# The first half's routing one step sooner in the 16-head attention loop

## The chip, the cores and the metric

The kernel runs on one core of one Trainium2 chip. The metric is the device time of that core in microseconds, the median over several executions. The core has five engines that run their own instruction streams and wait for one another only through semaphores: PE (TensorE, matmuls and transposes), DVE (VectorE), ACT (ScalarE), POOL (GpSimd, which also issues the indirect DMAs here) and SP (SyncE, plain DMAs).

## The reference, cut to what matters

`x` is 32 sequences of 64 tokens with 128 numbers each, so 2048 tokens. Four layers follow, each an attention over a context and a feed-forward part, both gated and added to `x`. Layers 2 and 3 matter here:

```python
# attention of layers 2 and 3: 16 heads of 8 numbers
scores = einsum('bhnd,bhmd->bhnm', Q, K) * SCALE
out = softmax(scores) @ V ...
x = x + tanh(g_xattn[L]) * (out @ Wo + bo)

# feed-forward of layer 2 (layer 3: the same with an inner width of 352, weights are the raw top scores)
logits = layernorm(x) @ w_gate                  # 8 experts
top_logits, sel = top_k(logits, 2)
probs = softmax(top_logits)
y = (silu(xn @ w1[e]) * (xn @ w3[e])) @ w2[e]   # for the two chosen experts e
x = x + tanh(g_ffn[L]) * sum(probs * y)
```

## The kernel before, in words

**Tiles.** The tokens are 16 tiles of 128 rows. `x`, all 16 tiles, stays in on-chip memory.

**The attention loop** of layers 2 and 3 (`heads_tensor`, `heads_vector`, `heads_scalar`, `att_pool`) is a software pipeline that each engine has in its own program. It runs 24 steps, numbered 0 to 23 here. `at(d)` is tile "step minus d". In step s, PE does in this order: scores of tile s-3 (L772), the q and k projections of tile s-2 (L778, L779), its v projection (L785), the first half of the turning of the probabilities of tile s-4 (L762), the turning of the input of tile s-1 (L795), the output projection of tile s-6 (L799), the weighted values of tile s-5 (L810, L815), and the second half of the turning of tile s-4 (L762). ACT does the exponentials (L671) and the copies out of the accumulators. DVE does the maximum (L531) and its subtraction (L534) for tile s-3, the reciprocal of the sums of tile s-5 (L538), the product with it (L541), the adding of the output of tile s-6 to `x` (L435) and the statistics of tile s-7 (L581). POOL does the layernorm of the next input (L622), adds the bias (L414) and spreads the keys over the heads (`kx`, L417), without which PE can't begin the scores.

**Routing of the first half.** The feed-forward part sorts tokens by expert. For tiles 0 to 7 (the first half) this is woven into the same loop. `route_step` is the loop's step minus 10, so route step 5 is loop step 15, and route step 9 is loop step 19. Statistics are gathered for four tiles at a time (`aggregate_quad`, `quad_roots`, route steps 0 and 4). `norm_pair` (POOL, L1427) normalises a pair of tiles, `turn_pair` (PE, L1441) transposes it, `copy_pair` (ACT, L1446) copies it out. Then `route_logits` (PE, L1451), `copy_logits` (ACT, L1456), `choose_experts` (DVE, L1467 to L1479), `rank_rows` with `copy_count` (PE and ACT, L1489 to L1497) and `place_rows` (DVE, L1507 to L1535), which gives each token its two rows in a DRAM buffer sorted by expert (`slot`) and the expert of each block of 128 rows (`owner`).

**After the loop.** In `blocks_pool` POOL issues 16 indirect DMAs for the first half (L1795), once `slot` is there. Meanwhile DVE, PE and ACT do the routing of tiles 8 to 15 in their programs behind the loop (`blocks_vector`, `blocks_tensor`, `blocks_scalar`). In layer 3 PE also turns the weights of the last four experts there (`turn_expert`, L1667, L1669). Then 46 blocks of 128 rows run: SP loads the rows (L1772), PE turns them (L1695) and multiplies (L1714, L1724), ACT and DVE do the gating (L1652, L1561), POOL scatters the results (L1808) and between the first twelve of them puts the second half's remaining 12 scatters of rows. Block 0 needs all 16 scatters of the first half.

**What ties the steps.** All engines run in program order. `turn_pair` waits for its pair's `norm_pair`; `copy_pair` for `turn_pair`; the pair's accumulator bank is shared with the v projection, which waits for the pairs copied so far (`pairs_turned_until`).

Of the kernel before, what the change touches and what calls it, by code (L numbers as in the profile page):

```python
# [101 lines left out]
def build(nc, a, out):  # L102
    with ExitStack() as ctx:
# [297 lines left out]
        def att_pool(pool, A):  # L401

            def body(at):
                if (i := at(0)) is not None:

                    pool.wait_ge(roots_ready, A.L - 1)
                    free_again(pool, in_turned, A.base, i, 2)
                    norm_tile(pool, A.sub, i)
                if (i := at(2)) is not None:

                    r = i.par
                    pool.wait_ge(in_turned, A.base + i.t + 1)
                    pool.wait_ge(row_copied, A.L + 1)
                    pool.tensor_tensor(x[:, i.t, :], x[:, i.t, :], bias_row[:, :], ALU.add).then_inc(x_biased, 1)  # L414
                    pool.wait_ge(qk_copied, A.base + i.t + 1)
                    free_again(pool, scored, A.base, i, 2)
                    pool.tensor_tensor(kx[:, r, :, :, :],  # L417
                                       kT[:, r, :].rearrange("p (b k) -> p b k", b=2).unsqueeze(2).broadcast_to([P, 2, 4, LEN]),
                                       head_mask.unsqueeze(1).unsqueeze(3).broadcast_to([P, 2, 4, LEN]), ALU.mult).then_inc(k_spread, 1)
                if A.L == 3 and (i := at(4)) is not None:  # L420
                    if i.t < 4:
                        add_late(pool, BLOCK[2], i.t)
                    if i.t in (3, 5):
                        quad_roots(pool, (i.t + 1) // 2, (i.t + 3) // 2)
                step = route_step(at)
                if step in (0, 4):
                    quad_roots(pool, step // 4, 4 * BLOCK[A.L].n + step // 4 + 1)
                if step in (1, 2, 5, 6):
                    norm_pair(pool, BLOCK[A.L], (1, 2, 5, 6).index(step))
            tile_steps(pool, body, ATT_DEPTH)  # L430

        def add_output(dve, A, i):
# [91 lines left out]
        def heads_vector(dve, A):  # L524

            def body(at):
# [28 lines left out]
                step = route_step(at)  # L555
                if step in (0, 4):
                    aggregate_quad(dve, BLOCK[A.L], step // 4)
                if step == 8:
                    choose_experts(dve, BLOCK[A.L], 0)
                if step == 9:  # L560
                    place_rows(dve, BLOCK[A.L], 0)
            tile_steps(dve, body, ATT_DEPTH)

# [2 lines left out]
            return i.t if (i := at(10)) is not None else None  # L566

        def pairs_turned_until(step):
            return sum(step > s for s in (2, 3, 6, 7))

        ln_links = [0]

# [89 lines left out]
        def heads_scalar(act, A):  # L662

            def body(at):
# [25 lines left out]
                if (i := at(4)) is not None:  # L690
                    copy_probs(i, 1)
                step = route_step(at)
                if step in (2, 3, 6, 7):
                    copy_pair(act, BLOCK[A.L], (2, 3, 6, 7).index(step))
                if step == 8:
                    copy_logits(act, BLOCK[A.L], 0)
                if step == 9:
                    choice_weights(act, BLOCK[A.L], 0)
                    copy_count(act, BLOCK[A.L], 0)
                if A.L == 3 and step in (9, 10):  # L700
# [53 lines left out]
        def heads_tensor(pe, A):  # L754
# [3 lines left out]
            def body(at):  # L758
# [60 lines left out]
                    pe.wait_ge(p_copied_act, A.base2 + 2 * i.t + 1)  # L819
                    turn_probs(i, 1)  # L820
                step = route_step(at)
                if step in (2, 3, 6, 7):
                    pe.wait_ge(v_copied, A.base + min(step + 9, TILES))
                    turn_pair(pe, BLOCK[A.L], (2, 3, 6, 7).index(step))
                if step == 8:
                    pe.wait_ge(v_copied, A.base + TILES)
                    route_logits(pe, BLOCK[A.L], 0)
                if step == 9:
                    rank_rows(pe, BLOCK[A.L], 0)
                if A.L == 3 and step in (9, 10):  # L830
                    turn_expert(pe, step - 7)
# [1219 lines left out]
```

## Time and profile before

| | us |
|---|---|
| median of three executions | 772.24 |
| lowest, highest | 768.53, 773.16 |
| the profiled execution | 768.73 |
| its span in the trace | 766.5 |
| PE busy | 602.0 (79%) |
| VectorE busy | 548.1 (72%) |
| ScalarE busy | 409.8 (53%) |
| GpSimd busy | 303.1 (40%) |

The busy shares are means over stages that have different limits. Layer 2's attention loop stands at about 327 to 420 us of the span, its blocks from about 441 us on; layer 3's loop ends at about 623 us, and its blocks begin at about 647 us. Row starts below are microseconds from the span's start.

### The profile page before, as it was taken

To read this page: it belongs to the slowest core of one execution; us is meant where nothing else is said; L and a number is where in the kernel's file an instruction comes from. 1 tells how busy PE (TensorE), PEld (TensorE's weight loads), DVE (VectorE), ACT (ScalarE), POOL (GpSimd) and SP (SyncE) were. 2 spreads that over 40 slices of the span, in tenths; PEclk is the share of its full clock that TensorE was granted. 3 is DMA by queue.
4 is the path that set the end of the run, shared out by engine and by line. 5 is a ranking of instruction groups with operands and counts; after the bars stand their busy time and mean duration, and the time that the engine had idled before them with its cause. 6 is when DMAs were issued, how large, how long until landed. Compare 5 with 4: busy or idle time off the path is not lost.

```text
span 766.5 us, 19439 instructions
## 1 busy us (share of the span) xinstructions
PE 602.0 (79%) x5964; PEld 501.6 (65%) x5967; DVE 548.1 (72%) x2126; ACT 409.8 (53%) x1046; POOL 303.1 (40%) x357
## 2 busy tenths in 40 slices
PE   0882664886799999689995496897999867999990
PEld 0661223775698989557664395896667646999990
DVE  4798995788977777848888554786798863656671
ACT  0575782884244444256662174674766524777650
POOL 3802461000000000055651667666866345575443
PEclk9995695896799999959999589998999966999995
DMA  6127106000000000000000133443300032232323
GB/s 172 25 47 284 53 2 183 1 2 8 8 22 21 21 16 12 0 1 3 3 3 9 55 94 107 122 141 95 108 3 3 2 88 69 66 87 76 116 78 92
DMA packets 50516, 44.00 MB, mean 57 GB/s; under 512 B 12831, under 2 KB 44605, under 8 KB 49917
## 3 DMA queue, kind: packets, MB, share of 16 engines
q1 hardware_dynamic: 45436, 32.44, 15.1%
q0 software_dynamic: 4992, 10.46, 4.2%
q8 instruction: 47, 0.77, 0.4%
q14 instruction: 41, 0.33, 0.1%
HBM read 25.02 MB, written 17.86 MB: 56 GB/s over the span
## 4 chain that ended last, share of the span: by engine, by line
PE 54%; DVE 18%; issue 7%; POOL 5%; ACT 4%; DMA 3%; SPq 0%; POOLq 0%; DVEq 0%; ACTq 0%
PE ps L1714 10%; PE ps L1162 8%; PE ps L1724 5%; PE ps L762 4%; POOL expert_rows L1795 2%; DMA expert_results<-space,b_to 2%; PE ps L772 2%; PE ps L785 2%; PE ps L1181 2%; PE ps L1179 2%; PE ps L1180 2%; PE ps L810 2%; PE ps L778 2%; DVE hs_col L931 1%; PE ps L815 1%
## 5 line engine op out<-in xcount | busy, mean ns | idle before, releaser
L1714 PE MATMUL ps<-space,xT 128*128 128x128 f32 (+1 forms) x920 | 121.5, 280 | 9.1 <-DVE space L1561 6.9
L1714 PEld LDWEIGHTS ps<-space,xT 128*128 128x128 f32 (+1 forms) x920 | 111.3, 190 | 11.8 <-ACT space L1646 8.6
L1808 POOL DMA_INDIRECT expert_results<-space,b_to x92 | 88.0, 957 | 69.3 <-DVE b_to L1556 37.8
L622 POOL TENSOR_SCALAR xn<-x,moments,rstd 128x128 f32<-128x128 f32 x32 | 25.5, 797 | 210.1 <-DVE rstd L613 208.4
L1319 DVE SCALAR_TENSOR_TENSOR x<-ps,ew,x 128x128 f32<-128x128 f32 x272 | 76.4, 344 | 28.1 <-PE ps L1162 25.0
L1795 POOL DMA_INDIRECT expert_rows<-sent,slot x64 | 61.9, 967 | 56.5 <-DVE slot L1529 38.2
L1162 PE MATMUL ps<-w_dn,space 128*128 128x128 f32 x544 | 73.0, 282 | 4.6 <-DVE space L1335 4.5
L1561 DVE TENSOR_TENSOR space<-sg,ps 128x256 f32<-128x256 f32 (+1 forms) x138 | 47.5, 372 | 39.4 <-PE ps L1724 27.8
L1162 PEld LDWEIGHTS ps<-w_dn,space 128*128 128x128 f32 x544 | 68.9, 192 | 10.2 <-DVE space L1335 5.3
L1644 ACT COPY xT<-w_block 128x512 f32 (+1 forms) x92 | 64.3, 698 | 18.2 <-issue 13.8
L1214 ACT ACTIVATE space<-ps 128x512 f32<-128x512 f32 x64 | 38.3, 598 | 58.3 <-PE ps L1181 57.8
L1724 PE MATMUL ps<-w_block,space 128*128 (+1 forms) x460 | 66.5, 275 | 1.9 <-DVE space L1568 1.9
L1652 ACT ACTIVATE sg<-ps 128x256 f32<-128x256 f32 (+1 forms) x138 | 42.7, 344 | 39.9 <-PE ps L1714 38.4
L667 ACT COPY probT<-ps 128x512 f32<-128x512 f32 x64 | 37.5, 587 | 46.2 <-PE ps L762 45.5
L1724 PEld LDWEIGHTS ps<-w_block,space 128*128 128x128 f32 (+1 forms) x460 | 58.6, 192 | 2.5 <-issue 2.5
L531 DVE TENSOR_REDUCE top<-ps 128x16 f32<-128x1024 f32 x32 | 38.7, 1210 | 21.9 <-PE ps L772 21.9
L762 PE MATMUL ps<-const,prob 128*128 128x128 f32 x256 | 43.3, 293 | 6.2 <-ACT prob L671 5.0
L417 POOL TENSOR_TENSOR kx<-kT,const 128x512 f32<-128x512 f32 x32 | 33.3, 1041 | 35.3 <-ACT kT L678 35.3
L534 DVE TENSOR_TENSOR prob<-ps,top 128x1024 f32<-128x1024 f32 x32 | 39.2, 1225 | 3.3
L762 PEld LDWEIGHTS ps<-const,prob 128*128 128x128 f32 x256 | 27.7, 144 | 19.0 <-ACT prob L671 9.4
L538 DVE RECIPROCAL rinvT<-ps 128x128 f32<-128x128 f32 x32 | 30.5, 954 | 8.6 <-PE ps L815 8.0
L1551 DVE SCALAR_TENSOR_TENSOR b_pick<-space,owner_f 128x4 f32<-128x4 f32 x92 | 19.8, 215 | 23.0 <-DMA expert_results<-space,b_to 21.2
(282 smaller groups left out, 1482.8 us busy)
## 6 DMA issues: line engine op xcount, KB each, us to landing
expert_rows<-w_block SPq DMA_DIRECT2D x4, 1552.5 KB, 10.3
space<-expert_rows SPq DMA_DIRECT2D x92, 67.5 KB
x_split<-expert_results SPq DMA_DIRECT2D x16, 256.0 KB, 4.0
w_block<-in_L_ffn_w_dram SPq DMA_DIRECT2D x2, 1024.0 KB, 6.8
space<-in_L_ffn_w_dram SPq DMA_DIRECT2D x32, 64.0 KB, 1.9
space<-in_L_ffn_W_dram SPq DMA_DIRECT2D x32, 64.0 KB, 2.2
expert_results<-space,b_to POOLq DMA_INDIRECT x92
space<-in_L_ffn_W_dram SPq DMA_DIRECT2D x8, 176.0 KB, 2.7
```

The lines of the kernel that those rows point to most:

```text
L531: dve.tensor_reduce(tp, sc, AX.X, ALU.max).then_inc(top_ready, 1)
L534: dve.tensor_tensor(prob[:, i.par, :].rearrange("p (g n k) -> p g n k", g=4, k=LEN), sc, tp.unsqueeze(3).broadcast_to([P, 4, 4, LEN]), ALU ...
L762: last = pe.transpose(ps[:, 4, P * m:P * m + P], prob[:, i.par, 512 * half + P * m:512 * half + P * m + P], ident)
L1162: last = pe.matmul(ps[:, BANK_Y[g % 2], P * j:P * j + P], h[0:size, g % 2, c, P * j:P * j + P], w_dn[0:size, r, :], start=(c == 0), stop=( ...
L1319: last = dve.scalar_tensor_tensor(x[:, t, :], ps[:, BANK_Y[g % 2], P * j:P * j + P], ew[:, t, bass.ds(n.n, 1)], x[:, t, :], ALU.mult, ALU.add)
L1561: ins = dve.tensor_tensor(b_hT[0:size, s % 2, some], sg[0:size, s % 2, some], ps[0:size, BANK_BU[s % 2], some], ALU.mult)
L1644: act.copy(b_w[:, (s + 1) % 2, 0:2 * W], w_up[:, bass.ds(expert, 1), 0:2 * W].rearrange("p a n -> p (a n)"))
L1652: ins = act.activation(sg[0:size, s % 2, some], ps[0:size, BANK_BG[s % 2], some], ACT.Silu)
L1714: last = pe.matmul(ps[0:size, bank[s % 2], P * c:P * c + P], b_w[:, s % 2, W * k + off:W * k + off + size], b_xT[:, s % 2, :], start=True, ...
L1724: last = pe.matmul(ps[:, BANK_BY[b % 2], 0:P], b_hT[0:size, b % 2, P * c:P * c + P], w_down[0:size, bass.ds(expert[b], 1), c, :].rearrange ...
L1795: pool.indirect_dma_start(B.rows[t // HALF], to, sent[:, t, :], None).then_inc(rows_placed[t // HALF], 16)
L1808: pool.indirect_dma_start(B.results[b // HBLOCKS], to, b_y[:, b % 4, :], None).then_inc(y_stored[b % 4], 16)
```

## The change

The pairs of tiles 4-5 and 6-7 are normalised together in route step 5 (before: steps 5 and 6). Their transposes and copies stand in route steps 5 and 6 (before: 6 and 7). The logits, their copy and the choice of experts stand in step 7 (before: 8), and the ranks, weights and places in step 8 (before: 9). Both layers are meant, and the second half is left as it is. No instruction is added or taken away.

```diff
@@ att_pool
-                if step in (1, 2, 5, 6):
-                    norm_pair(pool, BLOCK[A.L], (1, 2, 5, 6).index(step))
+                if step in (1, 2):
+                    norm_pair(pool, BLOCK[A.L], step - 1)
+                if step == 5:
+                    for p in (2, 3):
+                        norm_pair(pool, BLOCK[A.L], p)
@@ heads_vector
+                if step == 7:
+                    choose_experts(dve, BLOCK[A.L], 0)
                 if step == 8:
-                    choose_experts(dve, BLOCK[A.L], 0)
-                if step == 9:
                     place_rows(dve, BLOCK[A.L], 0)
@@ 
         def pairs_turned_until(step):
-            return sum(step > s for s in (2, 3, 6, 7))
+            return sum(step > s for s in (2, 3, 5, 6))
@@ heads_scalar
-                if step in (2, 3, 6, 7):
-                    copy_pair(act, BLOCK[A.L], (2, 3, 6, 7).index(step))
+                if step in (2, 3, 5, 6):
+                    copy_pair(act, BLOCK[A.L], (2, 3, 5, 6).index(step))
+                if step == 7:
+                    copy_logits(act, BLOCK[A.L], 0)
                 if step == 8:
-                    copy_logits(act, BLOCK[A.L], 0)
-                if step == 9:
                     choice_weights(act, BLOCK[A.L], 0)
                     copy_count(act, BLOCK[A.L], 0)
@@ heads_tensor
-                if step in (2, 3, 6, 7):
+                if step in (2, 3, 5, 6):
                     pe.wait_ge(v_copied, A.base + min(step + 9, TILES))
-                    turn_pair(pe, BLOCK[A.L], (2, 3, 6, 7).index(step))
-                if step == 8:
+                    turn_pair(pe, BLOCK[A.L], (2, 3, 5, 6).index(step))
+                if step == 7:
                     pe.wait_ge(v_copied, A.base + TILES)
                     route_logits(pe, BLOCK[A.L], 0)
-                if step == 9:
+                if step == 8:
                     rank_rows(pe, BLOCK[A.L], 0)
```

Line numbers of the changed kernel are larger by 3 from `heads_vector` on (L1427 becomes L1430, L1441 becomes L1444, and so on).

POOL in layer 2's loop, loop steps 15 to 17, before; `sent` is the normalised pair:

```order
L622 TENSOR_SCALAR xn<-x,moments,rstd 128x128
L414 TENSOR_TENSOR x<-x,bias_row 128x128
L417 TENSOR_TENSOR kx<-kT,const 128x512
L1427 TENSOR_SCALAR sent<-x,moments,rstd 128x128 x2
L414 TENSOR_TENSOR x<-x,bias_row 128x128
L417 TENSOR_TENSOR kx<-kT,const 128x512
L1427 TENSOR_SCALAR sent<-x,moments,rstd 128x128 x2
```

and with the change:

```order
L625 TENSOR_SCALAR xn<-x,moments,rstd 128x128
L414 TENSOR_TENSOR x<-x,bias_row 128x128
L417 TENSOR_TENSOR kx<-kT,const 128x512
L1430 TENSOR_SCALAR sent<-x,moments,rstd 128x128 x4
L414 TENSOR_TENSOR x<-x,bias_row 128x128
L417 TENSOR_TENSOR kx<-kT,const 128x512
```

The second pair has moved ahead of the bias and the key spreading of the next step.

PE at the seam of loop steps 15 and 16 in layer 2, before (the last rows of step 15, then the first of step 16):

```order
L810 MATMUL ps<-probT,vz 32x64 x16
L815 MATMUL ps<-probT,const 32x128 x8
L762 MATMUL ps<-const,prob 128x128 x4
L772 MATMUL ps<-kx,qT 64x256 x8
L778 MATMUL ps<-inT,att_w 128x128
```

and with the change:

```order
L813 MATMUL ps<-probT,vz 32x64 x16
L818 MATMUL ps<-probT,const 32x128 x8
L765 MATMUL ps<-const,prob 128x128 x4
L1444 MATMUL ps<-const,sent 128x128 x2
L775 MATMUL ps<-kx,qT 64x256 x8
```

The transposes of the third pair now stand ahead of the scores of tile 13, in the same loop step in which POOL normalises that pair.

DVE in layer 2's loop from the end of step 17, before:

```order
L581 BN_STATS stats<-x 128x6
L531 TENSOR_REDUCE top<-ps 128x16
L534 TENSOR_TENSOR prob<-ps,top 128x1024
L538 RECIPROCAL rinvT<-ps 128x128
L541 TENSOR_TENSOR oT<-ps,rinvT 128x128
L435 SCALAR_TENSOR_TENSOR x<-ps,gates,x 128x128
L581 BN_STATS stats<-x 128x6
L1467 MAX best<-logit 128x8 x8
```

and with the change:

```order
L584 BN_STATS stats<-x 128x6
L1470 MAX best<-logit 128x8 x8
L1473 TENSOR_TENSOR rmax<-best 128x8
L1475 MAX_INDEX besti<-best,logit 128x8 x8
L1477 CAST bestf<-besti 128x8x2
L1480 TENSOR_TENSOR hits<-const,bestf 128x64 x2
L1482 TENSOR_TENSOR counted<-hits 128x64
L534 TENSOR_REDUCE top<-ps 128x16
L537 TENSOR_TENSOR prob<-ps,top 128x1024
```

The choice of experts now stands ahead of the maximum and the subtraction of tile 15, the last tile of the loop; the places stand behind that step's statistics, ahead of the reciprocal of tile 14.

## Rows read from the trace of the kernel before

**Rows 1.** The page: the shares of the chain that ended last, by engine.

```profile
PE 54%; DVE 18%; issue 7%; POOL 5%; ACT 4%; DMA 3%; SPq 0%; POOLq 0%; DVEq 0%; ACTq 0%
```

**Rows 2.** Chain that ended last, layer 2's hand-over: start us, us, what.

```profile
416.53 0.19 DVE slot L1529
...
417.63 1.25 POOL expert_rows L1795
...
436.94 2.30 DMA expert_rows<-sent,slot
...
441.13 0.49 PE ps L1695
```

**Rows 3.** Timeline, layer 2, steps 15 and 16: start, us, engine, line, idle before.

```profile
393.38 1.57 POOL L1427 TENSOR_SCALAR sent<-x,moments,rstd 128x128 f32<-128x128 f32 x2
...
393.50 0.69 PE L772 MATMUL ps<-kx,qT 32*64 32x256 f32 x16 [1.20 <-issue]
```

**Rows 4.** Timeline, layer 3, the same place.

```profile
595.59 1.58 POOL L1427 TENSOR_SCALAR sent<-x,moments,rstd 128x128 f32<-128x128 f32 x2
...
595.70 0.69 PE L772 MATMUL ps<-kx,qT 32*64 32x256 f32 x16 [1.44 <-POOL kx L417]
```

**Rows 5.** Timeline, layer 2, loop steps 17 to 21.

```profile
401.78 0.66 PE L762 MATMUL ps<-const,prob 128*128 128x128 f32 x4
...
403.64 1.21 DVE L531 TENSOR_REDUCE top<-ps 128x16 f32<-128x1024 f32 x1
...
404.83 0.39 PE L799 MATMUL ps<-att_w,oT 128*128 128x128 f32 x2
...
406.17 0.66 PE L762 MATMUL ps<-const,prob 128*128 128x128 f32 x4
406.31 0.96 DVE L538 RECIPROCAL rinvT<-ps 128x128 f32<-128x128 f32 x1
...
408.56 0.27 ACT L1456 COPY logit<-ps 128x128 f32<-128x128 f32 x1 [1.11 <-PE ps L1451]
...
408.85 0.64 DVE L1467 MAX8 best<-logit 128x8 f32<-128x8 f32 x8 [0.74 <-ACT logit L1456]
...
411.80 0.96 DVE L538 RECIPROCAL rinvT<-ps 128x128 f32<-128x128 f32 x1
...
412.86 0.29 DVE L541 TENSOR_TENSOR oT<-ps,rinvT 128x128 f32<-128x128 f32 x1
...
414.30 0.17 DVE L1518 TENSOR_SCALAR need<-ps 128x8 f32<-128x8 f32 x1 [0.19 <-PE ps L1493]
...
417.41 0.94 DVE L538 RECIPROCAL rinvT<-ps 128x128 f32<-128x128 f32 x1
...
419.95 0.35 DVE L435 SCALAR_TENSOR_TENSOR x<-ps,gates,x 128x128 f32<-128x128 f32 x1 [0.75 <-PE ps L799]
```

**Rows 6.** Timeline, layer 2: end of the second half's routing, first block.

```profile
436.38 0.69 PE L1493 MATMUL ps<-counted,const 128*128 128x64 f32 x2
...
440.32 0.17 DVE L1535 CAST owner<-owner_f 1x23 int32<-1x23 f32 x1
...
444.81 0.42 DVE L1561 TENSOR_TENSOR space<-sg,ps 128x256 f32<-128x256 f32 x1 [3.09 <-ACT sg L1652]
...
449.30 0.96 POOL L1808 DMA_INDIRECT expert_results<-space,b_to  x1 [4.09 <-DVE b_to L1556]
```

**Rows 7.** Timeline, layer 3: end of the loop, and first block.

```profile
620.71 0.94 DVE L538 RECIPROCAL rinvT<-ps 128x128 f32<-128x128 f32 x1
...
644.14 0.22 DVE L1551 SCALAR_TENSOR_TENSOR b_pick<-space,owner_f 128x4 f32<-128x4 f32 x1 [0.89 <-DMA space<-expert_rows]
...
647.32 0.47 PE L1695 MATMUL ps<-const,space 128*128 128x128 f32 x1 [2.55 <-issue]
```

**Rows 8.** Windows: stretch, us, busy by engine, granted clock, DMA share, GB/s.

```profile
410.00:413.00 3.00, 2.68 (x60) 1.95 (x59) 2.66 (x17) 1.23 (x4) 0.00 (x0) 1.00 0.00 0
...
613.00:616.00 3.00, 3.00 (x54) 2.08 (x46) 2.04 (x7) 0.76 (x2) 0.00 (x0) 0.53 0.01 3
```

## The prediction

> **What bounds the kernel now.** I read the chain that ended last first, then the timeline around the places that the change touches, then the granted clock there. Over the whole span the chain is on PE for 54% and on DVE for 18% [rows 1], but the change touches only two places of it. The end of layer 2's attention loop is the first. There the chain runs from DVE's `slot` (the rows of the first half are placed) through POOL's 16 scatters, their landing and the loading of the rows, to PE's block 0 [rows 2]. From `slot` at 416.53 to the first turn of rows at 441.13 are 24.6 us, and the scatters take most of it. Every microsecond by which `slot` comes sooner is worth a microsecond there, as long as nothing else holds block 0. In layer 3 the same scatters are not the last thing: DVE takes up the first loaded rows at 644.14, while PE turns block 0's only at 647.32 [rows 7]. What holds PE is the routing of the second half and the weights turned behind it, which start from the last tile of the attention loop. So layer 2 asks for an early `slot`, layer 3 for an early end of the loop.
>
> **The change, part by part.**
>
> *The pair that is normalised and turned in one step.* Before, POOL normalised the third pair in loop step 15 and PE turned it in step 16, a step later. Now PE asks for it at the end of step 15, ahead of the scores of tile 13. In layer 2 POOL begins that pair at 393.38, after the keys of tile 13, and needs 1.57 us, so to 394.95 [rows 3]. PE's scores of tile 13 began at 393.50, and PE had already been idle for 1.20 us ahead of them, for the same keys [rows 3]. Now PE stands until about 395.05, turns the pair (an estimate of 0.2 us, from four-fold transposes of 0.66 in [rows 5]) and begins the scores at 395.3. That is 1.8 us later than 393.50. Layer 3: 595.59 + 1.58 + 0.1 + 0.2 = 597.5 against 595.70 [rows 4], also 1.8. Behind PE's wait stand the scores, the projections and the turning of tile 13's step; DVE waits for the scores, ACT for `turn_pair` (its copy now stands ahead of the exponentials of tile 12), and PE then runs without a gap until step 18. Nothing in between has slack, so I let the whole loop go 1.8 us later from there on. The turns themselves cost nothing new: they were in PE's stream before, one step later each. POOL's second pair, moved ahead of the keys of tile 14, takes 1.6 us more there. The keys of tile 14 are wanted only by the scores of step 17, also moved by 1.8, so this is covered; without that cover it would cost at most its own 1.6.
>
> *The logits and the choice in step 17.* Before, ACT copied the logits 2.39 us after PE began the second turning half of the step (406.17 to 408.56), DVE began 0.29 later, and 2.95 later it was free for the next reciprocal (408.85 to 411.80) [rows 5]. In step 17 that turning half stands at 401.78. So the copy comes at 401.78 + 2.39 = 404.17, the choice runs from 404.46 to 407.41, and only then does DVE take the maximum of tile 15, which it took at 403.64. All of these get the 1.8 on top. From the maximum to the reciprocal of tile 13 were 2.67 us (403.64 to 406.31), from a reciprocal to `need` 2.31 (411.80 to 414.30 less 0.19 idle), from `need` to `slot` 2.23, and from `need` to the next reciprocal 3.11 (to 417.41) [rows 2, 5]. DVE is the busy one throughout; PE's ranks are ready by about 410.0 on this scale and wait for nobody. The sum for `slot`: 407.41 + 2.67 + 2.31 + 2.23 = 414.62, plus 1.8 = 416.42. Before it was 416.53. **A whole loop step sooner in the program is worth about 0.1 us on the clock**: 1.8 is lost to POOL's pair, and the rest to the maximum, the subtraction and one more reciprocal, which DVE used to do ahead of the choice.
>
> *The tail of the loop.* The reciprocal of tile 14 now stands behind the places: 407.41 + 2.67 + 2.31 + 3.11 + 1.8 = 417.30. Its product begins 1.06 later (411.80 to 412.86) and lasts 0.29 [rows 5]. Only then may PE do the last two projections and the weighted values of tile 15, since they share one accumulator: 0.1 for the signal, then 1.48 from L799 to the reciprocal (404.83 to 406.31) [rows 5]. The reciprocal of tile 15 so comes at 417.30 + 1.06 + 0.39 + 1.48 = 420.2. Before it was 417.41, held by the places alone. The loop ends 2.8 us later in layer 2 (from 419.95 to about 422.8).
>
> *Layer 2's sum.* Block 0 waits for the scatters, which end 0.1 sooner. The second half's routing comes 2.8 later, and must stay hidden: PE ends its part at 437.07 [rows 6], then 439.9, ahead of 441.0; DVE ends at 440.49, then 443.3, and with about 0.6 us for the first block's marks (an estimate: three instructions of the size of L1551's 0.22 [rows 7]) is free at 443.9, ahead of the gating at 444.7 [rows 6]; POOL's four scatters ahead of result 0 ended at 445.21 (449.30 less 4.09), then 448.0, ahead of 449.2. The thinnest cover is DVE's 0.8. Sum: -0.1. If the cover goes, each further microsecond of tail costs one.
>
> *Layer 3's sum.* On its scale all stands 202.2 us later, but before the change it had lost another 1.1 there: its reciprocal of tile 15 stood at 620.71, 203.3 after layer 2's [rows 5, 7]. PE had gone to half the clock, 0.53 in 613 to 616 where layer 2 had 1.00 in 410 to 413 [rows 8]. With the change PE waits for DVE in that stretch rather than DVE for PE, so I let the 1.1 be absorbed: the new reciprocal of tile 15 stands at 420.2 + 202.2 = 622.4, 1.7 later; layer 3 has one DVE instruction less in its choice, so 1.6. The whole second half, the weights and block 0 move by that, and the blocks end the kernel. If tile 15's values run at half clock, it is up to 0.6 more; if the stall were hidden, it is -0.2. I take 1.6.
>
> *Total:* -0.1 + 1.6 = +1.5 us. On the profiled execution 768.73 + 1.5 = 770.2; that execution is 3.5 below the median shown, which I take as the base: 772.24 + 1.5 = 773.7.
>
> The Trainium skill ("TensorE: Matmul & The Clock Gate", section "Part 1: The HAM clock gate") says that TensorE is throttled by default and that activity releases the throttle. By that rule the longer wait at the seam of steps 15 and 16 could cost more than its own length; the traces bear it out in layer 3's dip alone. It is the second rival below.
>
> **The rivals.**
>
> 1. *The pair's wait is hidden and the move pays.* If PE's new wait is absorbed (DVE or ACT the true bound of steps 16 to 18), the 1.8 falls away: `slot` comes 1.9 sooner in layer 2, layer 3's end is -0.2. That is -2.1: 770.1. For it speaks that the chain has a stretch on ACT in step 18; against it that PE has no gap at all from 393.50 through step 17. A full step (4.6 us in each layer) can't be had, since the second half's routing holds PE until 437.07 anyway. Chance 0.14.
>
> 2. *The clock falls at the seam (slower).* PE's idle time ahead of the scores of tile 13 grows from 1.20 to about 3.0 us. Half clock came in layer 3 some steps later without any such stall, and lasted some 3 us, for a loss of 1.1 [rows 5, 7, 8]. In step 16, where PE is the bound, 3.3 us at half clock lose up to 1.7. Once in each layer: in layer 2 it eats the gain (+1.7 - 0.1) and, with a tail later by 4.5, the cover of 0.8 is gone too, so +1.6 there; in layer 3 it is 1.6 + 1.7. Together +3.2 for one dip (layer 3's) to +4.9 for both: 775.4 to 777.1. Slower than 1% (7.7 us) only if the clock stays at half through the rest of both loops. It decides when the granted clock in steps 16 and 17 is near 0.5. Chance 0.22.
>
> 3. *Layer 2's cover is gone without any dip.* The tail is my longest chain of estimates. If it is 2 us worse than I say, DVE's marks hold block 0 by 1.2 and layer 3 pays 2: +4.7, 776.9. Chance 0.10.
>
> **How the numbers follow.** The forecast, +1.5, has 0.50; the remaining 0.04 is for something that I don't see. The executions shown lie between 768.53 and 773.16, so a median carries some 2 to 3 us of its own, more than any of these effects. The range takes the first rival less some of that, and the second with all of it: 769 to 778. Its own range for the forecast would be 770.5 to 776. About 1% (7.7 us) is what such a measurement can tell from no change. Nearly all of each case lies within it: same 0.94, faster 0.02, slower 0.04.
>
> **What would show it.** In the changed profile: PE idle for about 3 us ahead of the scores of tile 13 in both layers, released by POOL's pair (wrong if under 2). Third pair's copy ahead of the exponentials of tile 12. Layer 2: from the scores of tile 13 to `slot` 21.1 us, against 23.0 before. `slot` to the end of the loop's last add 6.3 us, against 3.4. Block 0 at the same distance behind `slot`. Layer 3: rows loaded sooner than needed by over 4 us, block 0 later by 1.6 on the same scale. The prediction is wrong if the layer 2 `slot` comes over 1 us sooner, if the second half's routing holds block 0 of layer 2, or if the clock dips at the seam.

## The result, and the profile after

| | before | after |
|---|---|---|
| median of 20 executions each, us | 771.95 | 775.49 |
| lowest, highest | 765.94, 774.62 | 770.87, 781.44 |
| the profiled execution | 768.73 | 778.93 |
| its span | 766.5 | 776.7 |
| mean granted clock in its span | 0.884 | 0.872 |

The ratio of the times is 1.0053, with a 95% interval of 1.0028 to 1.0077. That is a loss of about 4.1 us (the two medians differ by 3.5), where +1.5 was forecast. It lies inside 1%, and inside the range of 769 to 778.

The seam of loop steps 15 and 16, timeline of after, layer 2 (start us, us, engine, line, operation, idle before and its releaser), and below it layer 3:

```profile
393.97 3.12 POOL L1430 TENSOR_SCALAR sent<-x,moments,rstd 128x128 f32<-128x128 f32 x4
...
395.64 0.41 PE L1444 MATMUL ps<-const,sent 128*128 128x128 f32 x2 [2.75 <-issue]
...
395.98 0.96 PE L775 MATMUL ps<-kx,qT 32*64 32x256 f32 x16
396.08 0.37 ACT L1449 COPY xT<-ps 128x256 f32<-128x256 f32 x1 [2.57 <-PE ps L1444]
396.35 1.06 ACT L674 ACTIVATE prob<-prob 128x1024 f32<-128x1024 f32 x1
```

```profile
601.02 3.12 POOL L1430 TENSOR_SCALAR sent<-x,moments,rstd 128x128 f32<-128x128 f32 x4
...
602.70 0.41 PE L1444 MATMUL ps<-const,sent 128*128 128x128 f32 x2 [2.98 <-issue]
603.03 0.69 PE L775 MATMUL ps<-kx,qT 32*64 32x256 f32 x16
```

PE stands idle for 2.75 and 2.98 us and then turns the pair, 1.67 and 1.68 us after POOL began it (the pair itself takes half of 3.12). The scores of tile 13 begin 2.01 us behind the start of POOL's pair in both layers; before, it was 0.12 and 0.11 [rows 3, 4]. The wait costs 1.9, where the prediction had 1.8. ACT's copy of the pair stands ahead of the exponentials of tile 12, as foretold. In the same place the granted clock falls. Windows of after (stretch, us, busy by engine, granted clock, DMA share, GB/s), layer 2 and layer 3:

```profile
397.00:400.00 3.00, 3.00 (x18) 2.44 (x19) 2.45 (x2) 1.41 (x4) 1.55 (x3) 0.55 0.00 0
400.00:403.00 3.00, 3.00 (x75) 2.13 (x75) 1.48 (x4) 1.78 (x5) 0.47 (x1) 1.00 0.02 5
...
605.00:608.00 3.00, 3.00 (x51) 2.56 (x51) 1.28 (x2) 1.15 (x4) 1.50 (x2) 0.52 0.00 0
```

and of before, the same two stretches behind its seam:

```profile
397.00:400.00 3.00, 3.00 (x51) 1.96 (x39) 2.46 (x5) 2.01 (x5) 1.60 (x3) 1.00 0.02 5
...
599.00:602.00 3.00, 3.00 (x61) 2.10 (x49) 2.31 (x6) 1.87 (x5) 1.80 (x3) 1.00 0.02 5
```

PE is busy all the time in these stretches. In the first and the third of after it runs at 1.2 GHz for most of the time, in before at 2.4. This is the mechanism of the second rival.

The end of layer 2's loop, timeline of after:

```profile
408.15 0.27 ACT L1459 COPY logit<-ps 128x128 f32<-128x128 f32 x1 [1.11 <-PE ps L1454]
...
408.45 0.65 DVE L1470 MAX8 best<-logit 128x8 f32<-128x8 f32 x8 [0.74 <-ACT logit L1459]
...
411.18 1.22 DVE L534 TENSOR_REDUCE top<-ps 128x16 f32<-128x1024 f32 x1
...
418.07 0.17 DVE L1532 CAST slot<-slot_f 128x16 uint32<-128x16 f32 x1
...
418.95 0.94 DVE L541 RECIPROCAL rinvT<-ps 128x128 f32<-128x128 f32 x1
```

```profile
420.69 0.77 PE L802 MATMUL ps<-att_w,oT 128*128 128x128 f32 x2 [2.85 <-DVE x L438]
421.39 1.08 PE L813 MATMUL ps<-probT,vz 128*32 128x64 f32 x32
422.24 1.08 PE L818 MATMUL ps<-probT,const 128*32 128x128 f32 x16
```

```profile
423.39 0.96 DVE L541 RECIPROCAL rinvT<-ps 128x128 f32<-128x128 f32 x1 [2.65 <-PE ps L818]
...
425.95 0.35 DVE L438 SCALAR_TENSOR_TENSOR x<-ps,gates,x 128x128 f32<-128x128 f32 x1 [0.75 <-PE ps L802]
```

These answer to [rows 5]. The choice stands ahead of the maximum of tile 15, and the places hold the reciprocal of tile 14, for which PE waits 2.85 us; PE then does the weighted values of tile 15 at half speed (1.08 us, against 0.65 at full clock in the same kernel). `slot` comes 24.10 us after the start of POOL's third pair, against 23.15 before (416.53 less 393.38 [rows 2, 3]), and the loop's last add 31.98 against 26.57 (419.95 less 393.38 [rows 3, 5]).

The hand-over to block 0 has changed its nature. The chain that ended last, after, in layer 2 (start us, us, what):

```profile
418.07 0.17 DVE slot L1532
...
418.86 0.17 DVE owner L1538
419.03 0.87 DVE rinvT L541
...
433.62 3.61 PE ps L1454 x16
...
442.63 0.62 PE ps L1496 x2
443.25 0.29 PE ps L1698
```

Before, it left DVE at `slot` and went through POOL and the DMA [rows 2]. Now it goes on through the tail of the loop and the second half's routing, and enters block 0 from PE's last rank matmuls. And POOL, timeline of after, in the place of [rows 6]:

```profile
446.45 0.96 POOL L1798 DMA_INDIRECT expert_rows<-sent,slot  x1 [7.12 <-DVE slot L1532]
...
450.24 0.96 POOL L1798 DMA_INDIRECT expert_rows<-sent,slot  x1 [0.30 <-issue]
...
451.50 0.95 POOL L1811 DMA_INDIRECT expert_results<-space,b_to  x1 [0.30 <-issue]
```

The second half's first four scatters run without a gap into the scatter of result 0, which before came after 4.09 us of idle time [rows 6]. The cover that the prediction put at 1.2 is used up.

In layer 3 PE's block 0 comes at 54.88 us behind the third pair, against 51.73 before (647.32 less 595.59 [rows 4, 7]), and two blocks run at half clock instead of one. After, timeline of PE:

```profile
655.90 0.47 PE L1698 MATMUL ps<-const,space 128*128 128x128 f32 x1 [2.65 <-issue]
...
657.05 2.77 PE L1717 MATMUL ps<-space,xT 128*128 128x128 f32 x12
...
659.83 2.77 PE L1717 MATMUL ps<-space,xT 128*128 128x128 f32 x12
```

**Where the profiled execution's 10.2 us went.** I cut the span at five places that both traces have: POOL's third pair and the scatter of result 0 in each layer, and the last scatter of a result in each layer. Up to layer 2's pair 0.6 us; pair to result 0, +1.6 in layer 2 (55.92 to 57.53) and +4.1 in layer 3 (61.31 to 65.44); the blocks 0.1 and 0.0; layer 3's front, from layer 2's last result to layer 3's pair, +3.1 (66.82 to 69.96); the rest 0.6. So 5.7 us lie where the change is. The 3.1 of the front do not belong to it: the second profile of the same kernel has 67.89 there, and the two of `d_order` below, whose median is under before's, have 69.43 and 69.40.

### The profile page after: what moved, and what is told of

It reads as the page before. It is cut to its first block, busy times and chain, and to the rows that moved or that the text cites. A ratio compares the mean times of both kernels' runs of the same rounds, so it can differ in the third digit from the quotient of the medians.

```text
span 776.7 us, 19442 instructions
## 1 busy us (share of the span) xinstructions
PE 616.1 (79%) x5967; PEld 511.9 (66%) x5967; DVE 548.1 (71%) x2126; ACT 410.4 (53%) x1046; POOL 302.9 (39%) x357
## 4 chain that ended last, share of the span: by engine, by line
PE 56%; DVE 21%; issue 7%; ACT 3%; POOL 3%; DMA 2%; SPq 0%; DVEq 0%; POOLq 0%; ACTq 0%
PE ps L1717 11%; PE ps L1165 8%; PE ps L1727 5%; PE ps L765 4%; PE ps L775 2%; PE ps L788 2%; PE ps L1184 2%; DMA expert_results<-space,b_to 2%; PE ps L1182 2%; PE ps L781 2%; PE ps L813 2%; PE ps L1183 2%; DVE hs_col L934 1%; DVE space L929 1%; PE ps L818 1%
## 5 line engine op out<-in xcount | busy, mean ns | idle before, releaser
L765 PE MATMUL ps<-const,prob 128*128 128x128 f32 x256 | 45.0, 302 | 3.6 <-ACT prob L674 2.4
```

What stands on the lines that cost most here:

```text
L765: last = pe.transpose(ps[:, 4, P * m:P * m + P], prob[:, i.par, 512 * half + P * m:512 * half + P * m + P], ident)
```

## The experiments

All stretches below are measured in this way, from the start of POOL's third pair: "S" is the start of PE's scores of tile 13, then `slot`, the loop's last add ("end"), and the scatter of result 0.

| kernel | S, layers 2, 3 | slot, L2 | end, L2 | result 0, L2 | slot, L3 | end, L3 | result 0, L3 |
|---|---|---|---|---|---|---|---|
| before | 0.12, 0.11 | 23.15 | 26.57 | 55.92 | 24.24 | 27.36 | 61.31 |
| after | 2.01, 2.01 | 24.10 | 31.98 | 57.53 | 23.76 | 30.32 | 65.44 |
| after_again | 2.25, 2.26 | 25.42 | 32.92 | 58.48 | 24.79 | 31.93 | 66.31 |
| a_pairs | 2.27, 2.02 | 28.98 | 32.10 | 62.06 | 25.98 | 29.09 | 63.73 |
| b_mid | 0.12, 0.12 | 21.23 | 27.95 | 55.23 | 20.87 | 27.43 | 61.61 |
| c_fill | 2.00, 2.00 | 22.58 | 30.46 | 55.95 | 22.22 | 28.64 | 61.47 |
| d_order | 0.11, 0.12 | 19.86 | 27.74 | 53.32 | 19.62 | 26.33 | 60.68 |
| d_order_again | 0.12, 0.12 | 19.87 | 27.76 | 53.31 | 19.77 | 26.40 | 60.68 |
| e_apart | 2.26, 2.26 | 25.46 | 32.91 | 58.54 | 24.75 | 31.90 | 66.31 |
| f_pairs_fill | 2.00, 1.99 | 26.30 | 29.72 | 59.06 | 26.05 | 29.17 | 61.99 |
| g_dve | 2.10, 2.01 | 24.48 | 31.21 | 57.49 | 22.72 | 29.14 | 63.94 |
| h_mid_dve | 0.13, 0.12 | 21.89 | 28.31 | 55.29 | 22.08 | 28.83 | 61.65 |
| i_pairs_order | 2.26, 2.01 | 24.66 | 31.08 | 58.45 | 21.51 | 28.08 | 62.53 |

The times of the experiments come from three sets, each with its own executions of before: 772.14 in the first (`a_pairs` to `d_order`), 770.72 in the second (`e_apart` to `h_mid_dve`), 770.66 in the third. `a_pairs` has 6 executions, `d_order` 8, the others 11 or 12.

### The change cut in two, and its wait filled or avoided

`a_pairs`: before with the pairs' part alone (normalised together in route step 5, turned and copied in steps 5 and 6); logits, choice, ranks and places stay in steps 8 and 9.

In short, against the changed kernel (three places at once):

```diff
@@ the changed kernel, in heads_vector, heads_scalar, heads_tensor
-                if step == 7:
+                if step == 8:
                     choose_experts / copy_logits / route_logits
-                if step == 8:
+                if step == 9:
                     place_rows / choice_weights, copy_count / rank_rows
```

> The pairs alone: normalised together in route step 5, turned and copied in steps 5 and 6, as in the change; the choice and the places stay in steps 8 and 9. Theory 1 (PE's wait for POOL's pair at the seam of loop steps 15 and 16 is most of the loss): PE idle about 2.8 us ahead of the third pair's turn in both layers, first half's slot 1.8 us later than before in each layer (3.0 or more if the clock dips behind the stall), whole kernel +3.5 to +6 us. Theory 2 (the choice and the places in front of DVE's attention work are most of the loss): the 1.8 us is made up for in the idle times further on, whole kernel within +1 us.

Measured: 779.55, ratio 1.0097 (1.0065 to 1.0130). The pairs' part alone costs at least as much as the whole change (1.0053 and, measured again, 1.0078), and more than either theory expected. Its `slot` in layer 2 comes 28.98 us behind the pair, against 25.42 in `after_again`, where the clock is down for as long behind the seam: the earlier choice takes back 3.6 of the 5.8 us that the pairs lose there.

`b_mid`: the changed kernel with the third pair turned and copied in the middle of route step 6, behind the weighted values, and the fourth at its end. PE then doesn't wait for a pair in the step that makes it.

```diff
@@ heads_tensor
+                if route_step(at) == 6:
+                    pe.wait_ge(v_copied, A.base + 15)
+                    turn_pair(pe, BLOCK[A.L], 2)
                 if (i := at(4)) is not None:
                     pe.wait_ge(p_copied_act, A.base2 + 2 * i.t + 1)
                     turn_probs(i, 1)
...
-                if step in (2, 3, 5, 6):
+                if step in (2, 3, 6):
```

> The change, but the third pair is turned and copied in the middle of loop step 16, behind the weighted values, so that PE doesn't wait for POOL at the seam; the fourth pair is turned at the end of that step as in the change; choice in step 7, places in step 8. Theory 1: PE idle at the seam 1.2 to 1.4 us as before, slot of layer 2 about 1.9 us sooner than before, the loop's end about 1 us later, whole kernel -1 to -3 us against before. Theory 2: the loss stays, slot no more than 0.5 us sooner and the second half's routing 3 us or more later, whole kernel +2 to +4 us.

Measured: 770.06, ratio 0.9979 (0.9960 to 0.9998). Scores of tile 13 in `b_mid`, timeline of PE, layer 2:

```profile
390.18 0.69 PE L777 MATMUL ps<-kx,qT 32*64 32x256 f32 x16 [1.20 <-issue]
```

Idle 1.20 us again, as in [rows 3], and no fall of the clock behind it. `slot` comes at 21.23. The prediction's arithmetic for the order of instructions had 416.42 less 393.38, or 23.04, with 1.8 of that for the wait: 21.24 without.

`c_fill`: the changed kernel with 18 transposes of the identity matrix on PE ahead of the wait for the third pair. The stall stays, filled with work that nobody reads.

```diff
         def turn_pair(pe, B, p):
-            pe.wait_ge(pair_normed, 8 * B.n + p + 1)
...
+            if p == 2:
+                for _ in range(18):
+                    pe.transpose(pair_bank(p)[:, 0:P], ident, ident)
+            pe.wait_ge(pair_normed, 8 * B.n + p + 1)
```

> The change, with 18 more transposes of the identity on PE (results overwritten, never read) in front of the wait for the third pair, so that PE is busy for about 2.6 us of its wait and the work's timing is else the same. If the dip of the granted clock behind the seam comes from PE's idle time there: clock 1.0 in loop steps 16 and 17 of both layers, layer 2's slot about 1.4 us sooner than with the change, whole kernel 1 to 3 us under the change (about +1.5 against before). If the dips have nothing to do with it: same as the change, +3.5 to +4.

Measured: 772.77, ratio 1.0009 (0.9985 to 1.0032). Timeline and windows of `c_fill`, layer 2:

```profile
393.79 0.44 PE L1447 MATMUL ps<-const,sent 128*128 128x128 f32 x2 [0.75 <-POOL sent L1430]
...
394.16 0.69 PE L775 MATMUL ps<-kx,qT 32*64 32x256 f32 x16
```

```profile
394.00:397.00 3.00, 3.00 (x41) 2.04 (x43) 1.94 (x2) 2.48 (x6) 2.49 (x4) 1.00 0.00 0
397.00:400.00 3.00, 3.00 (x74) 2.14 (x74) 2.32 (x6) 1.87 (x5) 0.69 (x2) 1.00 0.02 5
```

The scores come just as late (2.00 us behind the pair's start), but PE keeps 2.4 GHz. From the scores to `slot` are 20.58 us in layer 2 and 20.22 in layer 3. With the empty stall they are 22.09 and 21.75 in after, 23.17 and 22.53 in `after_again`. So the fall of the clock alone costs 1.5 to 2.6 us in a layer, about as much as the wait itself. In layer 3 `c_fill` is sooner still at result 0 (61.47 against 65.44), since there its first two blocks also run at full clock (1.49 us for the 12 matmuls, against 2.77 in after).

`d_order`: before's pairs, and another order of the routing. `route_logits` stands right behind the scores of tile 15, `copy_logits` behind the exponentials of that loop step, `choose_experts` between DVE's subtraction for tile 15 and the reciprocal of tile 13, and ranks, weights and places at the end of that step. Their old places in route steps 8 and 9 are given up.

```diff
@@ heads_vector, behind the subtraction (at(3))
+                if route_step(at) == 8:
+                    choose_experts(dve, BLOCK[A.L], 0)
@@ heads_scalar, behind the exponentials
+                if route_step(at) == 8:
+                    copy_logits(act, BLOCK[A.L], 0)
@@ heads_tensor, behind the scores
+                if route_step(at) == 8:
+                    pe.wait_ge(v_copied, A.base + TILES)
+                    route_logits(pe, BLOCK[A.L], 0)
```

> The pairs as in the kernel before. The logits stand behind the scores of loop step 18 instead of at its end, the choice of experts between DVE's subtraction and reciprocal of step 18, ranks and places at the end of step 18 instead of step 19. No wait at the seam and the choice doesn't stand ahead of tile 15's maximum. Worked out from the rows of before: layer 2's slot 2.9 us sooner than before, the loop's end within 0.5 us of before. Theory 1 and 2 both expect -2 to -3.5 us. If the first half's slot isn't what layer 2 waits for: 0.

Measured: 767.66, ratio 0.9935 (0.9911 to 0.9959), a little more than the 2 to 3.5 us expected. DVE in `d_order`, timeline, layer 2:

```profile
402.23 1.21 DVE L531 TENSOR_REDUCE top<-ps 128x16 f32<-128x1024 f32 x1
403.54 1.23 DVE L534 TENSOR_TENSOR prob<-ps,top 128x1024 f32<-128x1024 f32 x1
404.68 0.64 DVE L1467 MAX8 best<-logit 128x8 f32<-128x8 f32 x8
...
407.41 0.95 DVE L540 RECIPROCAL rinvT<-ps 128x128 f32<-128x128 f32 x1
...
411.84 0.17 DVE L1529 CAST slot<-slot_f 128x16 uint32<-128x16 f32 x1
```

No row here has an idle time: the logits are there when DVE has done the subtraction. `slot` comes 3.29 us sooner than before (19.86 against 23.15), and result 0 by 2.60. The rest of the gain is lost as the prediction's rival 1 says: PE of `d_order` goes from its last ranks to block 0 without a gap.

```profile
436.35 0.69 PE L1493 MATMUL ps<-counted,const 128*128 128x64 f32 x2
436.90 0.48 PE L1695 MATMUL ps<-const,space 128*128 128x128 f32 x1
```

### Three rivals for the stall's price

`e_apart`: the changed kernel, but the fourth pair is normalised in route step 6 again. If it were POOL's double step, with the keys of tile 14 behind it, that costs, this would take it back.

```diff
-                if step in (1, 2):
-                    norm_pair(pool, BLOCK[A.L], step - 1)
-                if step == 5:
-                    for p in (2, 3):
-                        norm_pair(pool, BLOCK[A.L], p)
+                if step in (1, 2, 5, 6):
+                    norm_pair(pool, BLOCK[A.L], (1, 2, 5, 6).index(step))
```

> The change, but the fourth pair is normalised in route step 6 again, as before the change (turned in step 6 as in the change); only the third pair is normalised in step 5. If normalising both together costs something by itself (POOL late with the keys of tile 14): 1 to 2 us under the change. If the loss lies in turning the third pair in the step in which it is normalised: the same idle time of 2.8 us at the seam, and the same time as the change within 1 us (+3 to +4 against before).

Measured: 774.49, ratio 1.0057 (1.0028 to 1.0086), as after. Normalising two pairs in one step is not the cause.

`f_pairs_fill`: `a_pairs` with the 18 transposes of `c_fill`.

> The pairs alone moved (as in the run a_pairs, +7.4 us), with the 18 transposes of the identity ahead of the wait for the third pair (results overwritten). If most of the +7.4 is the clock that falls behind the stall: +3 to +4.5 left, that is 1.8 of plain waiting in each layer, with clock 1.0 behind the seam. If the plain waiting is all of it: still +7.

Measured: 777.81, ratio 1.0082 (1.0045 to 1.0118), not clearly apart from `a_pairs` (1.0097). The seam is as in `c_fill`, at full clock. The stretches of its trace are better than those of `a_pairs` (result 0 by 3.00 and 1.74 us sooner, from the table), but the median doesn't follow: +7.1, where +3 to +4.5 was expected. The stretches leave something out. In both kernels with the filler PE has a wait of 2.4 us in the middle of layer 2's blocks, and the clock falls behind it. Timeline and windows of `c_fill`:

```profile
481.44 1.34 PE L1720 MATMUL ps<-space,xT 128*128 128x128 f32 x8 [2.38 <-DVE space L1567]
```

```profile
483.00:485.00 2.00, 2.00 (x11) 2.00 (x11) 1.29 (x6) 0.99 (x3) 1.23 (x2) 0.50 0.42 105
```

From result 0 to the last result of layer 2 they take 81.98 and 82.30 us, the eleven other profiles 78.86 to 80.32, where no wait in the middle of the blocks is longer than 2.07. Why the wait grows there is open, and so is the filler's worth in this kernel.

`g_dve` is the changed kernel, and `h_mid_dve` is `b_mid`, each with `choose_experts` in DVE's order where `d_order` has it, behind the subtraction for tile 15:

```diff
@@ heads_vector, behind the subtraction (at(3))
+                if route_step(at) == 8:
+                    choose_experts(dve, BLOCK[A.L], 0)
@@ at the end of the step
-                if step == 7:
-                    choose_experts(dve, BLOCK[A.L], 0)
```

> The change, with one thing moved on DVE: the choice of experts stands between the subtraction and the reciprocal of loop step 18 instead of ahead of tile 15's maximum. The wait at the seam stays. If the choice's place ahead of the maximum costs something of its own: loop's end 1 to 1.5 us sooner than with the change in both layers, whole kernel +0 to +2 against before, 2 us or more under the change. If the wait and its clock are everything: +3 to +4, as the change.

> Both cures at once: the third pair turned in the middle of loop step 16 (no wait at the seam) and the choice between DVE's subtraction and reciprocal of step 18. Layer 2's slot 2.5 to 3 us sooner than before, loop's end as before; block 0 of layer 2 held by the second half's routing, as in the run d_order. -3.5 to -5 us against before, the same as d_order, if the place of the choice on DVE is what pays; -2 (as b_mid) if it doesn't.

Measured: `g_dve` 777.48, ratio 1.0074 (1.0048 to 1.0099); `h_mid_dve` 770.69, ratio 1.0000 (0.9972 to 1.0027). The first is worse than either case expected, the second gains nothing where -2 or more was expected. The place of the choice on DVE was my theory for the gain of `d_order`, and alone it brings nothing. Beside their pairs, the two differ from `d_order` in where PE has the logits and ACT their copy. DVE of `h_mid_dve`, timeline, layer 2:

```profile
404.23 1.22 DVE L534 TENSOR_REDUCE top<-ps 128x16 f32<-128x1024 f32 x1 [1.13 <-PE ps L777]
...
414.12 0.17 DVE L1537 CAST slot<-slot_f 128x16 uint32<-128x16 f32 x1
```

There the 16 logit matmuls stand ahead of the scores of tile 15, and DVE waits 1.13 us for those scores. Its maximum begins 12.00 us behind the third pair (404.23 less 392.23), in `d_order` 10.25 (402.23 less 391.98), and `slot` 21.89 against 19.86. This points to the order on both engines as the gain of `d_order`: scores first, then logits, so that DVE has tile 15 to work on while PE and ACT make the logits. The next section has the kernel that differs from `g_dve` in this alone.

### The pairs' stall with the better order

`i_pairs_order`: `d_order` with the pairs' part of the change.

```diff
@@ d_order, in att_pool; likewise pairs_turned_until, heads_scalar, heads_tensor
-                if step in (1, 2, 5, 6):
-                    norm_pair(pool, BLOCK[A.L], (1, 2, 5, 6).index(step))
+                if step in (1, 2):
+                    norm_pair(pool, BLOCK[A.L], step - 1)
+                if step == 5:
+                    for p in (2, 3):
+                        norm_pair(pool, BLOCK[A.L], p)
...
-                if step in (2, 3, 6, 7):
+                if step in (2, 3, 5, 6):
```

> The order of the run d_order (logits behind the scores of loop step 18, choice between subtraction and reciprocal, places at the end of step 18) with the pairs of the change (third and fourth normalised together in route step 5, turned in 5 and 6), which that order doesn't need. If the pairs' wait at the seam is the loss by itself, whatever the order of the rest: idle 2.8 us at the seam, half clock behind it in at least one of the two layers, and 4 us or more slower than d_order in the same comparison (0 to +2 against before). If the wait only hurts together with the choice's new place: within 1.5 us of d_order.

`d_order_again` and `after_again` are the same kernels as `d_order` and the changed one, for a second measurement beside it.

> d_order again, for a second set of times and a second profile. Expected -3 to -5 us against before, no half clock at the seam of steps 15 and 16, layer 2's slot 19.5 to 20.5 us behind the start of the third pair. A gain under 2 us would say that the first set was lucky.

> The change itself once more, with a second profile, beside the two above. Expected +3 to +4.5 against before; PE idle 2.7 to 3 us at both seams; behind them half clock for 3 us or more in at least one of the two layers, if the stall makes the clock fall.

Measured: `i_pairs_order` 774.67, ratio 1.0060 (1.0034 to 1.0086); `d_order_again` 768.02, ratio 0.9961 (0.9936 to 0.9986); `after_again` 776.93, ratio 1.0078 (1.0050 to 1.0106). In one set, the pairs' part makes `d_order` 6.65 us slower. Against before, `i_pairs_order` (+4.0) and `after_again` (+6.3) lost more than was expected, and `d_order_again` (-2.6, or -3.0 by the ratio) gained at most the least that was expected.

`i_pairs_order` is `g_dve` with the logits behind the scores instead of ahead of them, and nothing else. In layer 3 neither has a fall of the clock at the seam. There DVE's maximum of tile 15 begins 10.13 us behind the scores of tile 13 and doesn't wait, against 11.34 with a wait of 1.12 for PE's scores in `g_dve`, and `slot` comes 19.50 behind them against 20.71. So the order on PE and ACT is worth 1.2 us of `slot`; the medians, from two sets, don't separate the two kernels (1.0060 and 1.0074).

The seam of `after_again`, timeline and windows, layer 2:

```profile
393.54 0.66 PE L1444 MATMUL ps<-const,sent 128*128 128x128 f32 x2 [2.74 <-issue]
...
394.13 1.16 PE L775 MATMUL ps<-kx,qT 32*64 32x256 f32 x16
```

```profile
394.00:397.00 3.00, 3.00 (x27) 1.89 (x28) 1.50 (x2) 1.85 (x4) 1.41 (x3) 0.50 0.00 0
397.00:400.00 3.00, 3.00 (x49) 2.45 (x49) 0.95 (x1) 1.23 (x4) 1.49 (x2) 0.51 0.00 0
```

Here the clock is low already when the pair is turned: 0.66 us for two transposes instead of 0.41, and the scores take 1.16 instead of 0.69. That is why S is 2.25 in some seams and 2.00 in others.

**All seams together.** The six profiles with the empty stall (after, `after_again`, `a_pairs`, `e_apart`, `g_dve`, `i_pairs_order`) have 12 seams. Behind 9 of them the granted clock falls to 0.5 for 3.4 to 6.8 us. The seven profiles without the stall or with it filled (before, `b_mid`, `c_fill`, `d_order`, `d_order_again`, `f_pairs_fill`, `h_mid_dve`) have 14, and it falls behind none. The same kernel shows both cases. PE's scores of tiles 13 and 14 in `i_pairs_order`, layer 2 (the clock falls), then layer 3 (it doesn't):

```profile
395.27 1.16 PE L775 MATMUL ps<-kx,qT 32*64 32x256 f32 x16
402.42 0.69 PE L775 MATMUL ps<-kx,qT 32*64 32x256 f32 x16
```

```profile
600.78 0.69 PE L775 MATMUL ps<-kx,qT 32*64 32x256 f32 x16
605.37 0.69 PE L775 MATMUL ps<-kx,qT 32*64 32x256 f32 x16
```

From one to the next are 7.15 and 4.59 us. In the 9 seams with a fall it is 6.01 to 7.28, in the 3 without and the 4 filled ones 4.59. So one fall costs 1.4 to 2.7 us.

**Does the stretch explain the time?** For each kernel, the change of "pair to result 0" against before, both layers added, beside the change of the median:

| kernel | stretches, us | median, us |
|---|---|---|
| d_order, d_order_again | -3.2, -3.2 | -4.5, -2.6 |
| b_mid | -0.4 | -2.1 |
| h_mid_dve | -0.3 | 0.0 |
| c_fill | +0.2 | +0.6 |
| i_pairs_order | +3.8 | +4.0 |
| f_pairs_fill | +3.8 | +7.1 |
| g_dve | +4.2 | +6.8 |
| after, after_again | +5.7, +7.6 | +3.5, +6.3 |
| e_apart | +7.6 | +3.8 |
| a_pairs | +8.6 | +7.4 |

The signs and the two groups agree; a single profile misses the median by up to 4 us. The other stretches are one reason: layer 2's blocks in the filled kernels, and layer 3's front. The clock is likely another, but only its mean over the whole execution is on record for those without a profile. Of after's 20 executions, the 7 with a mean granted clock of 0.882 to 0.887 took 770.87 to 772.77 us, and the 13 with 0.866 to 0.876 took 773.80 to 781.44.

## Why the prediction was right, and where it was short

The measured +4.1 is not the +1.5 that was forecast. The result lies inside the range because the range was drawn to hold the second rival with all of its loss, and two of the three signs by which the prediction called itself wrong are there: the clock dips at the seam, and in after the second half's routing holds block 0 of layer 2. What it had right are the wait and the order's arithmetic.

- **The pair's wait (1.8 us in a layer).** Right: 1.9 in after, 2.1 where the clock is low already, and visible where it was said to be. It isn't hidden: rival 1 falls, and `b_mid`, which takes the wait away, is the time that this rival gave (770.1 forecast, 770.06 measured, beside a median of before of 772.14).
- **`slot` in layer 2 (-0.1).** The order's arithmetic was exact: 21.24 without the wait, 21.23 in `b_mid`. With the wait it came 0.95 later than before in after and 2.27 later in `after_again`. From the scores of tile 13 to `slot` the prediction said 21.1, and 22.09 and 23.17 were measured. What was missing is the 1.5 to 2.6 of the fallen clock.
- **The clock at the seam (rival 2, 0.22).** This is the step that was weighed wrongly. I took it as possible, sized it at up to 1.7, and gave it a chance of 0.22, since before showed half clock only elsewhere. It came behind both seams of after and behind 9 of 12 in all. It should have been the forecast: +3.2 to +4.9 was its sum, and +4.1 is what the measured ratio gives. Its size was right for a fall of 3.4 us, which cost 1.4 to 1.5, and low for the falls of 6.8 us, which cost 2.3 to 2.7. Before's 1.20 and 1.44 us of idle time in the same place [rows 3, 4] never brought the clock down; 2.75 to 3.00 mostly did.
- **Layer 2's tail.** The end of the loop was said to come 6.3 behind `slot`. It came 7.88 behind in after and in `c_fill`, 6.72 in `b_mid`. The chain was right, but one of its terms, 1.48 from L799 to the reciprocal, was read at full clock; at half clock the same stretch took 2.70 (420.69 to 423.39). PE had stood idle for 2.85 ahead of it. I had allowed for 0.6, and in layer 3 alone.
- **Layer 2's covers.** Block 0 was to stay at the same distance behind `slot`, 24.6. It is 24.60 in `after_again` (50.02 less 25.42) and 24.98 in after, where PE's ranks hold it. From block 0 to result 0 it grew from 8.17 to 8.45, behind POOL's scatters. So the covers that I put at 0.8 to 1.2 are just used up, by 0.3 to 0.7 in all: rival 3's case at a small price, and by PE and POOL rather than by DVE's marks.
- **Layer 3 (+1.6).** The loop's end was 2.96 later in after, 4.57 in `after_again` and 1.28 in `c_fill`; without the wait, in `b_mid`, 0.07, where the prediction's own terms give -0.2. Right except for the clock. Block 0 rides on it (+3.15 in after). Then comes something that I had nowhere: a second block at half clock, 1.0 more up to result 0. What decides that is open: PE's wait ahead of block 0 is 2.55 in before and in `c_fill`, with one block at half clock in the one and none in the other, and 2.65 in after. The reading of what holds block 0 was incomplete, too: the last thing ahead of it in before are ACT's copies of the turned weights, up to 646.00, and then 1.32 us in which PE waits for nothing that the profile shows; PE's own turns ended at 644.8.
- **The upshot.** `c_fill`, whose seams stay at full clock, costs 0.6 (interval -1.2 to +2.5) where the forecast had 1.5, so the rest of the sum isn't told wrong, nor sharply tested. After's 7 executions with a mean granted clock of 0.882 to 0.887 have a median of 772.1. Before's executions in the same band, 33 in the three sets, have medians of 771.2, 769.8 and 769.4. So at a like clock after is still 1 to 3 us slower, which fits the wait.

By the Trainium skill ("TensorE: Matmul & The Clock Gate", section "HAM oscillation — how this bites in real kernels"), a wait for a DMA between pieces of PE's work can throttle it, so that the next piece starts slow. For a wait on a semaphore of POOL the trace agrees in kind (9 of 12 seams, against 0 of 14). The prediction cited another rule of that page and still took the seam at full clock.

## What to carry to other kernels

A wait on PE in the middle of a busy loop has two prices: its own length, and the work behind it at half clock. Here they were about equal (1.9 to 2.1 us, and 1.4 to 2.7). Work that nobody reads, put into the wait, took back the second price at the seam and none of the first, and in one of two kernels the median didn't follow; moving the waiting instruction behind other work, a half step later, took back both. When a choice is moved to an earlier step, ask what it passes on each engine: here the clear gain came with DVE's current tile ahead of it and PE's current scores ahead of the logits (`b_mid`, with neither, is only just clear of before), and that order, with the old pairs, beats both kernels (0.9935 and 0.9961 of before, in two sets).

## What the runs showed of the hardware

- The same stall doesn't always bring the clock down, and what decides it is open: `a_pairs`, `g_dve` and `i_pairs_order` have about the same stall in both layers, 2.75 us in layer 2 and 2.99 in layer 3, and the clock fell behind the shorter one alone. A longer stall isn't surer to bring it down in these traces.
- Eighteen 128x128 transposes, issued back to back into one bank, filled 2 us of waiting and kept the clock at 1.00 in all four seams that had them.
- POOL's scatters are issued 1.26 us apart however urgent they are (449.30, 450.56, 451.82 in before; 450.24, 451.50 in after). Four of them stand between 446.45 and result 0 at 451.50 in after, without a gap.
- Layer 3's front, which the change doesn't touch, took 66.66 to 69.96 us in the 13 profiles, with a granted clock of 0.95 to 0.88 (67.89 at 0.92 and 69.96 at 0.88 in the two profiles of after's kernel). A single profile of this kernel can't carry a claim of 3 us unless the stretch is named.
